# Zeroing only the free rows of the expert buffer by scatter, and another placement of the weight casts, in an eight-core attention and mixture-of-experts layer

## The diff under test

Before: 38 plain stores of 128 rows by 512 columns write zeros to all 2432 rows of `xg`. After: VectorE works out, from the position counts of each expert, the indices of the 2432 - 2048 = 384 rows that no token takes, three for each partition (`EMP`), and GpSimd scatters a tile of zeros to them with three indirect DMAs, behind the row scatters of token tile 3. Where the flag is set, the zeroing of the overflow area now covers all rows. The list of blocks cast ahead grows from seven to eight (the second-layer block of group 12 is new), and the four parts hold 3, 0, 3 and 2 blocks instead of 3, 1, 2 and 1: after the first two output-weight blocks, after the third, after the fourth, and after the first four loads of the ring.

```diff
--- before.py
+++ after.py
@@ -31,6 +31,8 @@
 MAIN = sum(CAP)
 OVER = (MAIN + np.cumsum([0] + [1025 - c for c in CAP])).tolist()
 ROWS = OVER[NE]
+NEMP = (MAIN - 2 * 1024) // 128
+assert NEMP * 128 == MAIN - 2 * 1024
 
 
 GROUPS = [(e, g) for e in ORDER for g in range(HE[e] // 1024)]
@@ -54,8 +56,8 @@
 
 
 
-CAST = [EX0 + 2 * g + 1 for g in range(13, 20)]
-CAST_PARTS = [CAST[0:3], CAST[3:4], CAST[4:6], CAST[6:7]]
+CAST = [EX0 + 2 * g + 1 for g in range(12, 20)]
+CAST_PARTS = [CAST[0:3], CAST[3:3], CAST[3:6], CAST[6:8]]
 
 
 
@@ -242,7 +244,7 @@
     epsc = sb("epsc", (128, 1), F32)
     wc = sb("wc", (128, 256), BF16)
     gat = sb("gat", (128, 16), F32)
-    slt = sb("slt", (128, 16), I32)
+    slt = sb("slt", (128, 16 + NEMP), I32)
     flg = sb("flg", (128, 1), I32)
     zt = sb("zt", (128, 512), BF16)
 
@@ -263,6 +265,7 @@
     ksel = hv(smx)[:, 520:1048]
     rws = smx[:, 0:512]
     Rr = hv(smx)[:, 0:1024]
+    zrow = hv(smx)[:, 0:1024]
     wc3 = wc[:].rearrange("p (t k) -> p t k", k=32)
 
     def msl(a, n=512):
@@ -441,9 +444,8 @@
                             place_of("D", place))
 
 
-    s_bkv, s_sml, s_sel, s_zero, s_rws = (sem("bkv_in"), sem("sml_in"),
-                                          sem("sel_in"), sem("zeroed"),
-                                          sem("rws_in"))
+    s_bkv, s_sml, s_sel, s_rws = (sem("bkv_in"), sem("sml_in"),
+                                  sem("sel_in"), sem("rws_in"))
     s_xr = [sem(f"xr_in{i}") for i in range(4)]
     s_scat = sem("scattered")
     s_cast = sem("cast")
@@ -474,7 +476,7 @@
     s_g, s_gra, s_rx = sem("gelu_h"), sem("row_act"), sem("route_exp")
     s_lg, s_grd, s_r = sem("logits_t"), sem("row_dve"), sem("route")
     s_gate = sem("gate_step")
-    PR, TE, M9C, P1 = 1, 2, 3, 4
+    PR, TE, M9C, P1, EMP = 1, 2, 3, 4, 5
     s_slot, s_flag, s_wc = sem("slots"), sem("flag"), sem("wc")
     s_rend = sem("route_end")
     s_sh, s_us = sem("sh_mm"), sem("sh_gelu")
@@ -1500,6 +1502,29 @@
         e.wait_ge(s_ini, 3)
         chain(lambda: ts(e, wc3[:, :, 0:8], r3(e1), -1.0, 10.0, ALU.mult,
                          ALU.add), s_wc)
+
+        om, mc, nq = ge[:, 0:8], ge[:, 8:16], ge[:, 16:24]
+        rs, nj, runs = ge[:, 24:25], ge[:, 32:32 + NEMP], ge[:, 40:40 + NEMP]
+        past = sl[:, 0:8 * NEMP]
+        chain(lambda: e.memset(smx[:, 0:512], 0.0))
+        chain(lambda: e.tensor_reduce(rs, trib, AX.X, ALU.add))
+        for k in range(NEMP):
+            chain(lambda: ts(e, nj[:, k:k + 1], rs, -1.0, -128.0 * k, ALU.mult,
+                             ALU.add))
+        chain(lambda: ts(e, om, ov, 0.0, None, ALU.min))
+        chain(lambda: tt(e, mc, om, capc, ALU.add))
+        f = ORDER[0]
+        chain(lambda: e.memset(nq[:, f:f + 1], -1.0))
+        for f, g in zip(ORDER, ORDER[1:]):
+            chain(lambda: stt(e, nq[:, g:g + 1], om[:, f:f + 1], -1.0,
+                              nq[:, f:f + 1], ALU.add, ALU.add))
+        for k in range(NEMP):
+            chain(lambda: stt(e, past[:, 8 * k:8 * k + 8], nq, nj[:, k:k + 1], mc,
+                              ALU.is_ge, ALU.mult))
+        chain(lambda: e.tensor_reduce(
+            runs, past.rearrange("p (k f) -> p k f", f=8), AX.X, ALU.add))
+        chain(lambda: tt(e, slt[:, 16:16 + NEMP], runs, nj, ALU.subtract), s_gate)
+        done = (s_gate, EMP)
         chain(lambda: tt(e, mx, g0, g1, ALU.subtract))
         chain(lambda: tt(e, mx, mx, lt, ALU.mult))
         chain(lambda: tt(e, gat[:, 0:8], g1, mx, ALU.add))
@@ -1582,7 +1607,7 @@
                     if yp >= 4:
                         e.wait_ge(s_ys[yp % 4], 16 * (yp // 4))
                     else:
-                        e.wait_ge(s_scat, 256)
+                        e.wait_ge(s_scat, 256 + 16 * NEMP)
                     e.tensor_copy(dst, src).then_inc(s_ye, 1)
                 else:
                     e.wait_ge(s_ye, nm - 2 * n)
@@ -1894,11 +1919,11 @@
         ring(RING[4:7])
 
         e.wait_ge(s_flag, 1)
-        e.wait_ge(s_zero, 16 * 2 * -(-MAIN // 128))
+        e.wait_ge(s_ini, 4)
         reg = e.value_load(flg[0:1, 0:1])
         with e.If(reg > 0):
             n = n_cast
-            for r0 in range(MAIN, ROWS, 128):
+            for r0 in range(0, ROWS, 128):
                 m = min(128, ROWS - r0)
                 for a in (0, 512):
                     e.dma_start(xg.ap()[r0:r0 + m, a:a + 512],
@@ -1917,6 +1942,12 @@
                         ap=slt[:, k * 8 + ti:k * 8 + ti + 1], axis=0),
                     grow(ti), None).then_inc(s_scat, 16)
             if ti == 3:
+                e.wait_ge(s_gate, EMP)
+                for k in range(NEMP):
+                    e.indirect_dma_start(
+                        xg.ap(), bass.IndirectOffsetOnAxis(
+                            ap=slt[:, 16 + k:17 + k], axis=0),
+                        zrow, None).then_inc(s_scat, 16)
                 ring(RING[7:8])
             elif ti == 7:
                 ring(RING[8:9])
@@ -1977,24 +2008,15 @@
         e.dma_start(sml[:], sml_t.ap()).then_inc(s_sml, 16)
         e.dma_start(sel, sel_h.ap()).then_inc(s_sel, 16)
         e.wait_ge(s_v, 16)
-        e.wait_ge(s_ini, 4)
-
-        def zeros(r0, r1):
-            for r in range(r0, r1, 128):
-                for a in (0, 512):
-                    e.dma_start(xg.ap()[r:r + 128, a:a + 512],
-                                zt[:]).then_inc(s_zero, 16)
 
         def residual(th, q):
             a = th * 8192 + q * 2048
             e.dma_start(two(rA[:, a:a + 2048]),
                         xsrc(th, q)).then_inc(s_xr[2 * th + q // 2], 16)
 
-        zeros(0, 1536)
         e.wait_ge(s_q, 16)
         residual(0, 0)
         residual(0, 1)
-        zeros(1536, MAIN)
         e.wait_ge(s_q, 24)
         residual(1, 0)
         residual(1, 1)
```

## What the kernel has to compute

```python
x = ln(x + attn(x))            # linear attention, 16 heads, 4 kv heads; ends with @ Wo.T
h = x @ down_w + down_b        # 2048 -> 1024
probs = softmax(x @ router_w + router_b - 1e-7 * cost)     # 8 experts
topv, topi = top_k(probs, 2); gate = softmax(topv)
out = 0
for k in range(2):
    for e, (w1, b1, w2, b2) in enumerate(experts):  # hidden 1024, 2048, 3072, 4096, twice
        hm = h * (topi[..., k] == e)                # zero rows where not chosen
        out += (gelu(gelu(hm) @ w1 + b1) @ w2 + b2) * gate[..., k]
# (in the reference the sum over e is taken before the gate)
out += 0.1 * (gelu(gelu(h) @ shared_w1 + shared_b1) @ shared_w2 + shared_b2)
x = ln(x + out @ up_w + up_b + gelu(x) @ core_w + core_b)
```

## The kernel as it stood

| | us |
|---|---|
| median of 3 runs | 1122.7 |
| lowest, highest | 1119.29, 1123.35 |
| the profiled execution | 1132.41 |
| its span, slowest core (7) | 1130.9 |
| spans of the other cores | 1118.7 to 1127.6 |

### Its profile

How to read it: one execution, slowest core, us unless ns; L and a number is a source line. 1 busy time by engine, 2 the same in 40 slices (tenths; PEclk the granted TensorE clock), 3 DMA queues, 4 the chain that set the end, 5 groups by cost and what they waited for, 6 DMA issues and landing times.

```text
span 1130.9 us, 19470 instructions; the slowest of 8 cores (1118.7 to 1130.9 us)
## 1 busy us (share of the span) xinstructions
PE 1024.9 (91%) x7130; PEld 588.0 (52%) x7130; DVE 429.2 (38%) x673; ACT 278.2 (25%) x488; POOL 230.3 (20%) x320
## 2 busy tenths in 40 slices
PE   4799999998979999989899969997898997889985
PEld 2344444443434444456577756653666775654442
DVE  0343343646658795105522202232121221113586
ACT  0110033442223344436421111111111111112226
POOL 8110130102011121621222212111211222234100
PEclk9999999999999999999999989998998999999988
DMA  9999999999999999999999999999999999998917
GB/s 143 176 180 167 156 183 138 160 148 202 190 124 127 155 156 120 211 204 168 165 177 170 174 180 165 202 207 164 196 168 217 200 221 208 218 217 240 223 40 265
DMA packets 95782, 201.42 MB, mean 178 GB/s; under 512 B 7089, under 2 KB 11953, under 8 KB 95682
## 3 DMA queue, kind: packets, MB, share of 16 engines
q0 software_dynamic: 77248, 161.50, 89.3%
q1 hardware_dynamic: 18434, 38.58, 11.3%
HBM read 306.74 MB, written 42.21 MB: 309 GB/s over the span
## 4 chain that ended last, share of the span: by engine, by line
PE 58%; DMA 31%; issue 3%; DVE 2%; POOL 2%; ACT 1%; POOLq 0%; ACTq 0%; DVEq 0%; SPq 0%
PE bk L156 57%; DMA rD<-wts 6%; DMA rC<-wts 5%; DMA rB<-wts 4%; DMA rS<-wts 4%; DMA rE<-wts 3%; DMA rE<-wb 3%; DMA rC<-wb 3%; PE bk L874 1%; DMA xg<-rC,slt 1%; DMA ms<-xg 1%; DMA yd<-ms 1%; ACT ms L160 1%; POOL ms L1927 0%; POOL xg L1915 0%
## 5 line engine op out<-in xcount | busy, mean ns | idle before, releaser
L160 ACT ACTIVATE rC<-bk,sml 128x192 bf16<-128x192 f32 (+3 forms) x160 | 76.8, 481 | 387.8 <-PE bk L156 387.8
L156 PE MATMUL bk<-rD,rB 128*128 128x128 bf16 x2048 | 122.9, 223 | 17.6 <-DMA rD<-wts 15.3
L156 PE MATMUL bk<-rC 128*128 128x512 bf16 (+5 forms) x720 | 121.1, 328 | 13.7 <-DMA rC<-wts 10.8
L156 PEld LDWEIGHTS bk<-rD,rB 128*128 128x128 bf16 x2048 | 119.3, 100 | 24.7 <-issue 23.4
L164 DVE TENSOR_TENSOR rA<-rA,bk 128x512 f32<-128x512 f32 x64 | 43.7, 683 | 188.9 <-PE bk L156 188.7
L156 PEld LDWEIGHTS bk<-rC 128*128 128x128 bf16 (+1 forms) x720 | 69.4, 102 | 61.2 <-issue 27.5
L156 PE MATMUL bk<-rD,rA 128*128 128x512 bf16 x256 | 60.4, 386 | 19.2 <-DMA rA<-x 19.2
L156 PE MATMUL bk<-rC,rE 128*128 128x512 bf16 (+4 forms) x512 | 74.5, 302 | 1.4 <-DMA rE<-wts 1.4
L156 PE MATMUL bk<-rE,rC 128*128 128x512 bf16 (+1 forms) x264 | 60.1, 380 | 7.5 <-DMA rE<-wts 3.2
L164 DVE TENSOR_TENSOR ms<-ms,bk 128x512 f32<-128x512 f32 (+1 forms) x52 | 35.6, 685 | 68.1 <-PE bk L156 68.0
L156 PEld LDWEIGHTS bk<-rC,rE 128*128 128x128 bf16 x512 | 47.8, 98 | 25.0 <-issue 2.0
(11 more groups left out here) (164 smaller groups left out, 1412.5 us busy)
## 6 DMA issues: line engine op xcount, KB each, us to landing
rE<-wts POOLq DMA_DIRECT2D x56, 512.0 KB, 27.7
rC<-wts POOLq DMA_DIRECT2D x50, 512.0 KB, 28.9
rD<-wts POOLq DMA_DIRECT2D x32, 512.0 KB, 26.3
rS<-wts POOLq DMA_DIRECT2D x30, 512.0 KB, 32.2
wb<-wts POOLq DMA_DIRECT2D x28, 512.0 KB, 68.8
rX<-wts POOLq DMA_DIRECT2D x22, 512.0 KB, 30.4
rA<-x POOLq DMA_DIRECT2D x16, 512.0 KB, 47.6
rA<-x SPq DMA_DIRECT2D x8, 1024.0 KB, 33.2
```

The source lines that it names most:

```text
L156: return e.matmul(o, lt, r, start=a, stop=z, skip_group_check=skip)
L160: return e.activation(o, i, f, **kw)
```

## Forecast, written ahead of the run

The prediction took TensorE, 91% busy, and weight loads reaching it late to set the end. Its terms, -4.2 - 3 + 1.5 = -5.7 us from 1122.7, gave 1117.0 us, range 1107 to 1128.

## Timing with the edit

The edit cost 1.0% of the run time.

| | before | changed |
|---|---|---|
| median us (4 runs each) | 1123.03 | 1135.24 |
| lowest, highest | 1119.29, 1126.48 | 1133.5, 1138.21 |
| ratio, 95% interval | | 1.0104 [1.0068, 1.0141] |

The changed kernel is 1.0% slower, where 1117.0 us was predicted in a range up to 1128. The profiled execution of it took 1133.5 us and has a span of 1131.9 us, beside 1130.9 us in the profile of before, whose execution (1132.41 us) was the longest of its kernel. So the two spans do not show the difference, and the medians and the waits are what to compare.

The account below looks back on a forecast made before the run.

Parts of the forecast that it names:

- the charge for the join: At the join before the expert stage: 1.5 us lost to row scatters landing later behind the larger cast backlog.
- the strongest way to the other side: Casts at 402 us not absorbed before 478 us, scatters and rows 8 us later: 1129 us; slower by over 0.5%: 0.19.
- 24 us less DMA work: At 136 to 232 us, scatters replacing zero stores save 24 us of DMA work, alone returning nearly nothing as TensorE was full.
- 4.2 us for the fourth output weights: TensorE's wait for the fourth output weights should go once the cast block ahead of them moves: -4.2 us.
- 3 us back in the expert stage: Mid expert stage, one second-layer block read as bf16 cuts TensorE's 15.3 us of rD weight waits: -3 us.
- The index chain and three more scatters fit: Some 20 small vector operations end at about 463 us; three 0.96 us issues fit a gap before the fifth scatter pair.

## Looking back

### Why the prediction was wrong

**The main cause.** The change puts a second cast block (4 MB read, 2.1 MB written) in GpSimd's queue at about 398 us, 50 us ahead of the row scatters of the routing, and leaves the DMA engines without work for some 14 us between 240 and 267 us, where a block had stood before. The scatters stand behind it, and the last one lands 23.4 us after its issue in the mean of the cores (19.2 to 27.9), where it was 4.4 to 12.0 us on the five cores whose chain it lay on before. TensorE waits 12.7 to 21.5 us for the first expert's rows, 17.3 in the mean of the cores, where it had waited 1.5. With the one block dropped the wait was 2.7 us and the kernel took 1.0036 of the time before instead of 1.0104. With the block moved to the place at 213 us that the change had emptied, the wait was 2.9 us and the ratio 0.9968. So with the stores of zeros gone the block's place, and not its existence, makes the loss: 1.36%, 15 us, lies between two kernels with the same work. With the stores kept, the eight blocks cost as much in either placement (1.0128 and 1.0146 of the time before). What counts is whether all DMA work queued ahead of the scatters is done when they are issued.

The Trainium skill, DMA: Bandwidth & Descriptors, says under "Two DMAs through the same engine are not ordered" that within one queue of one DMA engine descriptors start in order, and under "Queues, rings and completion order" that an engine takes turns between the queues that have work. The traces agree with the first: the landing of the row scatters behind the casts in GpSimd's queue went from 7.4 and 10.6 us to 24.2 and 24.7 (medians of the two groups, core 6). They do not go against the second: the read of the rows, in SyncE's queue, went from 9.50 to 10.44 us on the slowest cores. But it was issued after the scatters had landed, and so behind the casts in time, so it does not test how an engine shares its time between a backlog of casts and another queue.

**The step that failed: the charge for the join.** The prediction charged 1.5 us for scatters behind a larger backlog, and took the extra block as mostly absorbed between its issue at 402 us and the last scatter at 478 us. The charge measured 15.8 us in the mean of the cores (17.3 less 1.5). Two readings led there.
- A block was costed at 12 us, 2.1 MB at the 178 GB/s mean of the whole span. The mean is not the rate of that stretch: in 430 to 460 us core 6 moved 146 GB/s before the change and 122 after it, at a DMA share of 1.03 and 1.02. From 2.1 MB and these rates a block is an estimate of 14 to 17 us, and the median landing of the scatters of one core rose from 7.4 us to 24.2, by 16.8.
- Slack was assumed although none had been read. On the slowest core of before the DMA share was 1.01 in 430 to 460 us already, and TensorE waited 2.8 us for the rows. The prediction itself had opened with DMA engines that show no idle stretch before the tail, which leaves nothing to absorb a block with.

The prediction did name this as the strongest way to the other side, with 8 us and 1129 us. The mechanism was that one, twice as large.

**24 us less DMA work bring nearly nothing by themselves: right that they gain nothing, but they cost something.** With the scatters for the stores alone, and the casts as before, the kernel took 1.0045 of the time before, and the DMA engines stood idle for about 14 us of 360 to 395 us (a share of 0.61 in the mean of the cores). With stores and scatters both it took 1.0006, so the 0.4% goes with the removal of the stores. What the prediction missed is what that room is for. With the stores kept, eight blocks with only one of them at 398 us (parts of 3, 1, 3 and 1) took 1.0146 of the time before; with the stores gone, 0.9968. Stores and seven blocks fill the time up to the routing with no idle stretch; stores and eight overfill it, in both placements tried; eight without the stores fit, if none of the time is left empty.

**In the changed kernel it is left empty.** By taking the block from between the third and fourth output weights, the change leaves a DMA share of 0.42 in 240 to 267 us on core 6 where it was 1.03, about 16 us without work (0.58 of 27). In the mean of the cores it is 0.475, so 14.2 us, and the same amount is missing ahead of the scatters: with the block moved back into that stretch (share 1.04) the wait was 14.4 us less (17.3 to 2.9). The prediction saw the block leave and did not ask what the queue would do in its place.

**4.2 us for the fourth output weights: the mechanism right, the size too large.** The wait is gone on all cores, but it had been there on three of them only (2.6, 2.9 and 4.2 us), 1.2 us in the mean. It was read from the slowest core alone. In the changed kernel it could not show in the end either, as the join behind it is set by the DMA queue on all cores.

**3 us back in the expert stage: right in direction, too small.** Waits for DMA between 560 and 1045 us fell from 37.4 to 26.9 us in the mean. Part of this is the cheaper read: with the block moved and hardly a wait at the join, the waits were 31.3 us, against 38.1 us with the block dropped. The rest may be the late start, in which the loads catch up; no run shows that by itself. So about 10 of the 15.8 us lost at the join return, and a lower clock takes some away again: in 490 to 540 us, behind the wait, 0.81 was granted against 0.98 in the mean of the cores.

**The index chain and three more scatters fit: right.** The issues in the changed kernel, core 6:

```profile
456.21 0.96 POOL L1940 DMA_INDIRECT xg<-ms,slt  x1 [0.30 <-issue]
457.48 0.96 POOL L1947 DMA_INDIRECT xg<-smx,slt  x1 [0.30 <-issue]
458.75 0.96 POOL L1947 DMA_INDIRECT xg<-smx,slt  x1 [0.31 <-issue]
460.02 0.96 POOL L1947 DMA_INDIRECT xg<-smx,slt  x1 [0.30 <-issue]
```

The first zero scatter (L1947) follows the last row scatter at the usual 0.30 us, with no wait for the indices, and the kernel before with scatters and stores both took 1.0006 of its time.

**What stays open.** The two kernels with zero scatters, no stores and only seven blocks are slower than before, by 0.45% and 0.36%, although neither the chain and scatters (1.0006 with the stores kept) nor the wait at the join (1.3 and 2.7 us) accounts for it. One profile of each points to the expert stage: between 560 and 1045 us TensorE waits 39.4 and 38.1 us for DMA there, against 35.0 us with the stores kept and the scatters added. The kernel before itself, with 37.4 us, lies between, but its profiled execution was 9.4 us above its median. Why loads in the expert stage should be later for stores removed 400 us ahead of it is not known, and that part of the changed kernel's 1.04% is not explained. Nor do the terms close: 15.8 us lost at the join, 10.5 and 1.2 us returned make 4.1, and the mean spans of the two profiles differ by 2.2 us (1127.0 less 1124.8), where the medians differ by 12.2. The long execution that was profiled of before may hide the rest.

### What to carry to other kernels

Work that is put early into a queue as filler has a deadline: the next transfer in the same queue that somebody waits for. Before moving it, read the DMA share of the stretch that it leaves and of the one that it goes to. Here, with a share of 1 just ahead of the join, nearly the whole length of what was added arrived at the join, and the time of the emptied stretch did not come back. Cost it at the rate of that stretch, and on all cores, not the slowest alone. And where removed transfers bring nothing, the room is still worth what can be put in it: here a cast block, in the right place, made a loss of 1.0% a gain of 0.3%.

### What was not expected of the hardware

- Plain 128 KB stores of zeros on SyncE's queue, issued from 136 to 232 us in the kernel before, and cast blocks on GpSimd's queue draw on the same capacity: with the stores the eight casts gave a wait of 22.2 us at the join, over 200 us later, without them 2.9.
- In every profile with the zero scatters the cores of one die lost about 4 us of TensorE time between 380 and 480 us (92.5 to 93.7 us busy, against 97.0 to 97.5 on the other die), not always the same die. The waits of ScalarE in that stretch are put down to no engine of the core. The cores that lost it waited less for the rows afterwards: 0 us against 4.5 to 6.6 with both zeroings, 12.7 to 15.6 against 19.1 to 21.5 in the changed kernel. That goes with the kernel with both zeroings taking 1.0006 of the time before. It is not bound to the scatters: with the stores and eight blocks, and no zero scatter, one core lost as much (93.4 us busy) and another of its die part of it (95.7). The cause was not tried.
